# Causal mask of the transposed scores: from matmuls that add it in PSUM to a select on GpSimd over the exponentials

## What was changed

The twelve matmuls of a step that add `mask[:, 1]` to the diagonal tiles of the transposed scores are gone, and the exponentials are taken unmasked. GpSimd then sets the entries of the diagonal tiles where the key is later than the query to zero, in place in `pt`, with one `affine_select` for each of the six blocks; the weighting matmuls wait for `masked` instead of `e_exp`. The selects that GpSimd issues in step p are those of the exponentials of step p + 1, placed among the instructions that split Q and K. The maxima of the plain scores are masked as before.

```diff
--- before.py
+++ after.py
@@ -435,6 +435,7 @@
         max_in = sem2("max_in")
         e_pe = sem("e_pe")
         e_exp = sem("e_exp")
+        masked = sem("masked")
         pv_pe = sem("pv_pe")
         ov_ready = sem("ov_ready")
         ovT_pe = sem("ovT_pe")
@@ -658,6 +659,18 @@
                 n = num(i, p, 3)
                 m = (p + 3) % 2
                 c = 5 * (n - 1)
+
+                def causal(k):
+
+                    if not s2:
+                        return
+                    pool.wait_ge(e_exp, 6 * num(i, p) + k + 1)
+                    settle(pool, passed)
+                    ns = 4 if k % 3 == 0 else 2
+                    t = pt[:, k].rearrange("q (a t) -> q a t", a=2 * ns)[:, :, 0:P]
+                    g_.affine_select(t, t, [[0, 2 * ns], [1, P]], ALU.is_ge, 0.0, base=0,
+                                     channel_multiplier=-1).then_inc(masked, 1)
+
                 if s1:
                     rsqrt(0, var1, rstd1, n)
 
@@ -675,18 +688,28 @@
                     g_.tensor_tensor(qk[:, 0], rc[:, 0, 0], rc[:, 0, 1], ALU.subtract).then_inc(pool_chain, 1)
                     pool.wait_ge(k_rot, n)
                     g_.tensor_tensor(qk[:, 1], rc[:, 1, 0], rc[:, 1, 1], ALU.subtract).then_inc(pool_chain, 1)
+                causal(0)
+                causal(1)
+                if s1:
                     pool.wait_ge(pool_chain, c + 2)
                     if not first(i, p, 2):
 
                         pool.wait_ge(parts_out, 16 * (n - 1))
                     g_.tensor_tensor(split[:, 0], qk[:], zeros[:], ALU.add).then_inc(pool_chain, 1)
+                causal(2)
+                if s1:
                     pool.wait_ge(pool_chain, c + 3)
                     g_.tensor_tensor(rest[:], qk[:], split[:, 0], ALU.subtract).then_inc(pool_chain, 1)
+                causal(3)
+                if s1:
                     pool.wait_ge(pool_chain, c + 4)
                     g_.tensor_tensor(split[:, 1], rest[:], zeros[:], ALU.add).then_inc(pool_chain, 1)
+                causal(4)
+                if s1:
                     pool.wait_ge(pool_chain, c + 5)
                     g_.tensor_tensor(split[:, 2], rest[:], split[:, 1], ALU.subtract)\
                         .then_inc(split_ready, 1)
+                causal(5)
                 if s3:
                     pool.wait_ge(x2_ready, num(i, p))
                     if not first(i, p, -2):
@@ -990,19 +1013,15 @@
                     for s in range(ns):
                         for g in range(2):
                             rows = slice(64 * g, 64 * g + KM)
-                            mm(pse[:, k % 2, g, s * w:(s + 1) * w],
-                               k_st[rows, p % 4, s0 + s, j * P:(j + 1) * P],
-                               q_st[rows, p % 4, s0 + s, T - w:T], start=(s == 0), stop=False)
-                    for g in range(2):
-
-                        last = mm(pse[:, k % 2, g].rearrange("q (s t) -> q s t", s=ns)[:, :, 0:P], identb[:],
-                                  mask[:, 1, 0:ns], start=False, stop=True)
+                            last = mm(pse[:, k % 2, g, s * w:(s + 1) * w],
+                                      k_st[rows, p % 4, s0 + s, j * P:(j + 1) * P],
+                                      q_st[rows, p % 4, s0 + s, T - w:T], start=(s == 0), stop=(s == ns - 1))
                     last.then_inc(e_pe, 1)
 
                 def weigh(half, a):
 
 
-                    pe.wait_ge(e_exp, 6 * (n - 1) + 3 * half + 2 + a)
+                    pe.wait_ge(masked, 6 * (n - 1) + 3 * half + 2 + a)
                     p1 = pt[:, 3 * half].rearrange("q (g s t) -> q g s t", g=2, s=4)
                     p0 = pt[:, 3 * half + 1 + a].rearrange("q (g s t) -> q g s t", g=2, s=2)
                     for tile in range(2):
```

## The computation

```python
h = _L0_tok_ref(...)
h = h + _L0_attn_ref(_layernorm(h), Wq, bq, Wk, bk, Wv, bv, Wo, bo)
h = h + _L0_ffn_ref(_layernorm(h), router_w, w1, w2)

# in _L0_attn_ref, after the projections and the rotation of Q and K:
scores = jnp.einsum('bhqd,bhkd->bhqk', Q, K) * (1.0 / jnp.sqrt(hs))
causal = jnp.tril(jnp.ones((T, T), dtype=bool))
scores = jnp.where(causal, scores, -10000000000.0)
att = jax.nn.softmax(scores, axis=-1)
y = jnp.einsum('bhqk,bhkd->bhqd', att, V)
y = y.transpose(0, 2, 1, 3).reshape(B, T, H)
return jnp.einsum('bth,oh->bto', y, Wo) + bo
```

## The kernel as it stood

| | |
|---|---|
| median of 3 runs | 4340.53 us (4326.46 to 4365.96) |
| the profiled execution's own time | 4330.93 us |
| its span in the profile | 4328.7 us |
| TensorE matmul busy | 3855.4 us, 89% of the span |
| VectorE busy | 2832.9 us, 65% |
| GpSimd busy | 1939.6 us, 45% |
| ScalarE busy | 1154.2 us, 27% |
| mean granted TensorE clock | 0.922 |
| from 500 to 2000 us (attention) | matmul busy 1346.9 of 1500 us, VectorE 1109.2, GpSimd 689.5, ScalarE 448.8 |
| granted clock there, by 500 us | 0.86, 0.88, 0.89 |
| from 2300 us on (experts) | matmul busy 1960.9 of 2028 us, granted clock 0.99 |

### Its profile

One profiled execution on the slowest core, in us unless ns is written; L12 is line 12 of the kernel. 1 busy time (PEld: TensorE's weight loads), 2 busy tenths in 40 slices (PEclk: granted clock), 3 DMA queues, 4 the chain that ended last, 5 costly groups with the idle time before them and its releaser, 6 DMA issues. The chain is left out here.

```text
span 4328.7 us, 85897 instructions
## 1 busy us (share of the span) xinstructions
PE 3855.4 (89%) x28159; PEld 2965.1 (68%) x28288; DVE 2832.9 (65%) x7786; ACT 1154.2 (27%) x1906; POOL 1939.6 (45%) x1739
## 2 busy tenths in 40 slices
PE   3759988898898988899866999999999999999998
PEld 2535555555555555555536889888898989889897
DVE  8958776777777677786654655565565555556554
ACT  4723322232232323332221221222222221221221
POOL 1224444444454445444432545445454544545444
PEclk9979888989898888997878999999999999999999
DMA  2532333233333333333312222221212122232211
GB/s 65 132 93 71 64 70 72 62 63 72 69 69 72 61 70 69 72 73 62 67 36 64 36 56 41 43 45 25 41 24 44 29 40 53 40 63 44 34 29 21
DMA packets 261042, 244.56 MB, mean 56 GB/s; under 512 B 89849, under 2 KB 229225, under 8 KB 260768
## 3 DMA queue, kind: packets, MB, share of 16 engines
q1 hardware_dynamic: 179072, 159.84, 16.7%
q0 software_dynamic: 72512, 66.55, 10.3%
q10 hardware_dynamic: 9184, 14.68, 1.0%
HBM read 144.82 MB, written 120.89 MB: 61 GB/s over the span
## 5 line engine op out<-in xcount | busy, mean ns | idle before, releaser
L1458 PE MATMUL ps_y<-wb,hT 128*128 128x256 f32 x7872 | 973.8, 285 | 0.8 <-DVE hT L45 0.8
L1458 PEld LDWEIGHTS ps_y<-wb,hT 128*128 128x128 f32 x7872 | 957.5, 193 | 1.4 <-DVE hT L45 1.4
L1443 PE MATMUL ps_h<-xT_f,wa 128*128 128x512 f32 (+1 forms) x4224 | 935.9, 381 | 2.7 <-DVE xT_f L45 2.7
L1443 PEld LDWEIGHTS ps_h<-xT_f,wa 128*128 128x128 f32 x4224 | 764.3, 189 | 148.9 <-issue 3.0
L1339 ACT ACTIVATE h_raw<-ps_h 128x512 f32<-128x512 f32 (+1 forms) x704 | 406.4, 579 | 1545.4 <-PE ps_h L1443 1527.1
L1294 POOL DMA_INDIRECT x<-token_rows,tok_in x348 | 379.8, 1091 | 915.7 <-DVE ys L1407 811.1
L861 DVE TENSOR_REDUCE nmax<-psm 128x2 f32<-128x512 f32 (+1 forms) x768 | 508.9, 687 | 272.9 <-PE psm L1047 269.0
L602 ACT ACTIVATE pt<-pse 128x1024 f32<-128x1024 f32 x384 | 387.6, 1023 | 967.5 <-PE pse L998 965.5
L1316 POOL DMA_INDIRECT out_rows<-ys,tok_out x328 | 532.8, 1624 | 102.9 <-issue 102.9
L1407 DVE TENSOR_SCALAR ys<-ps_y,x 128x256 f32<-128x256 f32 x328 | 144.0, 480 | 597.7 <-PE ps_y L1458 597.7
L654 POOL TENSOR_TENSOR rstd<-rstd,halfneg 128x2 f32<-128x2 f32 x128 | 91.7, 716 | 926.2 <-DVE rstd L751 925.8
(11 more groups left out here) (170 smaller groups left out, 4785.6 us busy)
## 6 DMA issues: line engine op xcount, KB each, us to landing
split_parts<-split SPq DMA_DIRECT2D x64, 384.0 KB
token_rows<-xa SPq DMA_DIRECT2D x64, 264.0 KB, 2.2
h<-mixed SPq DMA_DIRECT2D x128, 128.0 KB, 2.3
x<-h SPq DMA_DIRECT2D x64, 256.0 KB, 6.3
out_rows<-base SPq DMA_DIRECT2D x64, 256.0 KB, 6.6
q_st<-split_parts SPq DMA_DIRECT2D x128, 96.0 KB
k_st<-split_parts SPq DMA_DIRECT2D x128, 96.0 KB
c_in<-in_cT SPq DMA_DIRECT2D x64, 128.0 KB, 2.9
```

The costliest lines, as they stand in the source:

```text
L1443: hmm = mm(ps_h[:, fb % HB, 0:w], wa[:, p, a, kc, fb * P:(fb + 1) * P], xT[:, o, kc, 0:w], start=(kc == k == 0), stop=(kc == KC - 1 and k ...
L1458: ymm = mm(ps_y[:, t // 2, t % 2], hT[:, b, a, fb, t * P:(t + 1) * P], wb[:, p, o, fb], start=(fb == k == 0), stop=(fb == FB - 1 and k == 2))
```

## Expected

The prediction took GpSimd's in-order chain from the sixth exponential to xn as the bound: some 6.2 us a step plus about 1 us, 7 us times 64 is 450 us, so 4340 becomes 4790 us, range 4650 to 4980.

## Measured

The edit cost 10.5% of the run time.

| | before | after |
|---|---|---|
| median | 4333.49 us (4307.03 to 4365.96) | 4789.27 us (4778.58 to 4799.98) |
| ratio, 95% interval | | 1.1048 [1.0966, 1.1129] |
| span in the profile | 4328.7 us | 4776.5 us |
| mean granted TensorE clock | 0.922 | 0.832 |
| from 500 to 2000 us: matmul busy, granted clock | 1346.9 us; 0.86, 0.88, 0.89 by 500 us | 1116.3 us, 0.70 |

A forecast was written before the change was run, and what follows sets the result against it.

The forecast's parts named there:

- The chain: GpSimd behind the sixth exponential: select 0.7, base 1.3, scatters 5.1, power 0.8 us; xn starts at 20.2 instead of 13.5 us.
- The gain from the matmuls: TensorE, transposed scores: twelve mask matmuls removed, about 2 to 2.4 us a step; sixth exponential at 12.3 instead of 13.6 us.
- 0.5 us regained: Attention step behind the start of xn: about 0.5 us regained, so a step grows by some 6.2 us.
- 1 us for the clock and the DMA queue: Attention step: about 1 us added for later split parts crowding the DMA queue and matmuls at a lower clock after the gap.
- The rows: Profile rows of the kernel before, giving instruction times and one step's order: sixth exponential ends 13.6 us into a 28 us step.
- The price of the selects: GpSimd: six selects of 4096 elements per partition a step in all, 5 to 10 us a step.
- The late split parts: Split parts issued later on GpSimd crowd the DMA queue; counted within the extra of about 1 us a step.
- The path that the prediction described, with one chain: xn waits for sixth exponential, select, base, scatters, power; with the power moved ahead, 4180 to 4330 us was expected.
- The rival with the clock as the main cause: Attention stage, TensorE: idle gap lowers granted clock from 0.88 to 0.70; filling it should save 60 to 200 us; no chance given.

## Afterwards

### Why the prediction was right, and which of its steps were off

The main cause: the selects were put into GpSimd's in-order program with waits for the next step's exponentials, and what stands behind them there now waits too. With those six waits alone added to the kernel before, no select and all mask matmuls kept, it took 4709.3 us against 4231.68 us; the changed kernel took 4790.19 us on the same chip. So order without work costs 478 us, where the whole change costs 559 us. The prediction (4790 us, 4650 to 4980) named this, and 4789 us was measured. That it came within 1 us is luck, as its terms were off by up to 0.5 us a step, and 0.5 us makes 32 us over 64 steps.

Point by point:

- The chain was right in its parts. It was forecast that behind the sixth exponential come a select of 0.7 us, base of 1.3, scatters of 5.1 and the power of 0.8, together 7.9 us, and then xn. In the trace after, xn starts 7.9 us behind that exponential, and in the mean of 38 steps at 23.0 us instead of 15.2. The period grew from 30.3 to 38.2 us; nearly all of it is this.
- The gain from the matmuls was mis-sized. The sixth exponential was to end 1.3 us earlier in a step. From the first matmul of the step's transposed scores, the origin of the forecast, it ends at 15.6 us instead of 16.4 in the mean, 0.8 us earlier (0.2 us from the first exponential, ahead of which the first block's masks stood). The matmuls themselves were more than forecast: its own rows, four at 0.33 us and two at twice that, add up to 2.6 us and not to 2 to 2.4, and they were busy 133.6 us from 500 to 2000 us, 2.7 us a step. What the removal freed became idle time: up to the sixth exponential TensorE was busy 12.3 of 15.1 us instead of 14.7 of 15.3, at a granted clock of 0.82 instead of 0.80, and it now waits there 2.0 us a step for VectorE's maxima. VectorE is later because four of its small routing instructions take 1092, 793, 732 and 386 ns in the mean, where they took 175, 210, 177 and 177 ns, 2.3 us a step, while GpSimd's selects and splits run. The forecast put this side of the selects at nothing. It is read from the traces; no run took it away.
- Behind xn two terms were forecast, 0.5 us regained and 1 us for the clock and the DMA queue. Both are there. TensorE's wait for the maxima's DMA, 1.3 us a step before, is 0.1 us after. The granted clock from xn to the next step fell from 0.97 to 0.68, and with extra matmuls put into the gap, which brought it back to 0.92, that part took 14.1 us instead of 15.2. From xn to the next step's first score matmul it was 13.9 us and is 14.7, 0.8 us more where 0.5 was forecast.
- Together, 7 us a step were forecast, 7.9 came in the stage's middle, and (2385.6 - 1920.0) / 63 = 7.4 from the first exponential of the stage to the last.
- The rows were read from one step. It was short: 28 us where the mean is 30.3, with the sixth exponential at 13.6 us where the mean is 16.4. In it the power came just in time for xn; in the mean it ended 2.2 us ahead. The sum used differences, so little hangs on it.
- The price of the selects was forecast at 5 to 10 us a step; they take 4.8 us. Of this only the last one's 0.64 us stands in the chain to xn.
- The late split parts were named, but as a small extra. They are a second full successor. With the power alone moved ahead of the last select the wait of xn vanished, and the kernel still took 4766.74 us, because TensorE now waited for the maxima's DMA (224.1 us in 53 waits from 500 to 2500 us), which stood in the SP queue behind the late stack loads, and because its clock up to the sixth exponential was 0.52. With only the splits moved, 4757.38 us. With both, 4443.84 us: 346 us back, where each alone gave 23 (on the other chip) and 33. The path that the prediction described, with one chain, would have had this run at 4180 to 4330 us.

The rival with the clock as the main cause fell: fourteen extra matmuls a step, put into the gap, raised the granted clock from 0.831 to 0.882 (in the stage from 0.70 to 0.80, not to the 0.88 of the kernel before), and the time fell only from 4790 to 4747 us. What of the clock came back was worth one or two per cent.

What stays open: with both moved, the kernel is still 5% slower than the one before, a step of 32.5 us instead of 30.3. Up to xn it is no longer than before, although the matmuls are gone; four of VectorE's routing instructions take 701, 668, 559 and 493 ns in the mean there, where they took 177, 175, 273 and 175 ns, 1.6 us a step, and TensorE waits 1.6 us a step for VectorE. Behind xn it is 2.5 us longer, at a granted clock of 0.70 instead of 0.97. What keeps the clock low there was not tried, nor what the kernel would take without the slow instructions. Nor was a kernel without either mask, so the worth of the removed matmuls with no wait at all was not measured.

### What to carry to other kernels

Before work moves to an engine that looks half idle, read its program in order and ask what stands behind the place of insertion and who waits for it: here 4.8 us of cheap work cost 7.9 us a step, and the six waits without any work cost 6.8 us. If a moved instruction has to wait for something late, put everything that others need ahead of it, and count every successor, those that lead through a DMA queue too: freeing one of the two chains gave about 1%, freeing both gave 7%.

### What the runs showed of the hardware that was not expected

- VectorE instructions on 128x16 elements with two operands in SBUF took 0.17 us while GpSimd had no instruction at work, and in the changed kernel up to 1.1 us while a select or an add ran there. One of them in the kernel before and in the changed one, from 500 to 2000 us (times, busy us, mean ns, idle ahead):

```profile
L798 DVE SCALAR_TENSOR_TENSOR rt<-oh,lg 128x16 f32<-128x16 f32 x50 | 8.7, 175 | 0.0
...
L821 DVE SCALAR_TENSOR_TENSOR rt<-oh,lg 128x16 f32<-128x16 f32 x39 | 42.6, 1092 | 0.0
```

  The slow ones ended within some hundredths of a microsecond of GpSimd's instruction. A reduction with one operand was not held: with the power and the splits both moved ahead, one took 0.17 us at 1805.07, during a select. The selects are not needed for it: with only the six waits added to the kernel before, the same instruction took 953 ns in the mean, against GpSimd's late split instructions. The Trainium skill, "SBUF — State Buffer", section "Who interferes with whom", says that an instruction of VectorE with two SBUF inputs contends with one of GpSimd that reads SBUF, and calls the port pair that they share an exclusive lock; the trace agrees with these numbers. A kernel with many small VectorE steps thus pays for work on GpSimd by the count of its steps.
- The granted clock of a busy TensorE can stay at half (1.2 GHz). Between 1819 and 1838 us of the changed kernel, behind an idle time of 1.71 us, the matmuls were busy 17.81 of 19 us at a granted clock of 0.54: it fell to half at 1820.8 and rose again at 1854.6. The Trainium skill, "TensorE: Matmul & The Clock Gate", section "What's actually happening", describes a gate that passes part of the clock's pulses depending on how busy the engine has been; the two levels of this trace, full and half, agree with it. Such a stretch does not fall at the same place in every step: in the mean the clock was 0.82 up to the sixth exponential, 0.52 during the wait and 0.68 behind it.
